# Norm epsilon, negation and mean-square scaling moved from VectorE to GpSimd, MLP weights loaded after the first columns, b1 of graph 0 added by TensorE, and new instruction orders, in a four-layer graph network

### Which function is being tuned?

```python
h = jnp.maximum(_layernorm(x, axis=-1), 0.0)
x = x + _L0_gnn_ref(h, adj, ...)      # and so for L1, L2, L3

# L0: MLP
agg = epsilon * x + jnp.einsum('bnm,bmd->bnd', adjacency, x)
h = jnp.einsum('bnd,dh->bnh', agg, W1) + b1
h = jax.nn.silu(_rmsnorm(h, rms_weight))
out = jnp.einsum('bnh,hd->bnd', h, W2) + b2
# L1
h = layer_norm(x, ln_gamma, ln_beta)
agg = jnp.einsum('bij,bjh->bih', adj, h)
conv = agg @ W_rel + b_rel + h @ W_root
return x + jax.nn.relu(conv)
# L2
return adj @ (x @ weight) + bias
# L3, five times, A = (adj != 0)
m = h @ weight[l]
agg = jnp.einsum('bij,bid->bjd', A, m)
h = _gru_cell(agg, h, w_ih, w_hh, b_ih, b_hh)
```

### Which lines change?

1. Layer norms: the epsilon addition and the negation of the mean are made by GpSimd right before its power; the RMS norm's scaling by 1/H and its epsilon too.
2. Graph 0: b1 is added by TensorE. Two matmuls of a 128x128 matrix of 1/128 with b1's high and low part open each MLP bank, the eight additions on VectorE fall away for this graph, the square reads the bank, and the normalisation writes the tile straight from it. Four banks are used in place of three. The two parts and the matrix are made by ScalarE (one copy) and VectorE (two operations).
3. W1, W2, b1 and the RMS weight are loaded on SyncE's queue behind graph 0's last column, no longer on ScalarE's at the start.
4. All engines get new orders; the lists have fewer warming matmuls. The head of TensorE's list, old and new:

```diff
 PE_HEAD = [
-    "0 eps 0, 0 warm 2, 0 gather 0 0 0, 0 warm 2, 0 gather 0 0 1, 0 eps 1, 0 gather 0 1 0",
-    "0 gather 0 1 1, 0 gather 0 0 2, 0 gather 0 1 2, 0 gather 0 0 3, 0 gather 0 1 3, 0 warm 2",
-    "0 mlp1 0, 0 mlp1 1, 0 mlp1 2, 0 mlp1 3, 0 mlp1 4, 0 mlp1 5, 0 mlp1 6, 0 mlp1 7, 0 fold 0",
...
+    "0 eps 0, 0 gather 0 0 0, 0 gather 0 0 1, 0 eps 1, 0 gather 0 1 0, 0 gather 0 0 2",
+    "0 gather 0 1 1, 0 gather 0 0 3, 0 gather 0 1 2, 0 mlp1 0, 0 mlp1 1, 0 mlp1 2, 0 mlp1 3",
+    "0 gather 0 1 3, 0 mlp1 4, 0 mlp1 5, 0 warm 1, 0 mlp1 6, 0 mlp1 7, 0 hidT 0, 0 hidT 1",
...
```

The rest of the diff, without the lists:

```diff
@@ -508,7 +506,9 @@
         ag_hi_done = sem("ag_hi_done", 6)
         ag_lo_done = sem("ag_lo_done", 6)
         hid_done = sem("hid_done", KT)
-        hid_biased = sem("hid_biased", KT)
+        b1_hi_done = sem("b1_hi_done", 0)
+        b1_ready = sem("b1_ready", 0)
+        hid_biased = sem("hid_biased", KT, 0)
         squared = sem("squared", KT)
         mseps_done = sem("mseps_done", KT // 2)
         rrms_done = sem("rrms_done", KT // 2)
@@ -559,8 +559,12 @@
             return (0, 0, None, 1, 0)[j] * parts(f, 1) + c + 1
 
 
+
+        b1_hi, b1_lo, share = h_hi[:, 0:H], h_lo[:, 0:H], h_hi[:, H:H + P]
+
+
         def mlp1_bank(f, t):
-            return bank[t % 3] if f == 0 else P_F[(2, 0, 2, 0, 2, 0, 0, 2)[t]]
+            return bank[(0, 1, 2, 5)[t % 4]] if f == 0 else P_F[(2, 0, 2, 0, 2, 0, 0, 2)[t]]
 
         def hidT_bank(f, t):
             return P_F[1 + t % 2] if f == 0 else P_F[1]
@@ -629,6 +633,14 @@
                 sp.wait_ge(out_done, nth(out_done, g, c + 1))
                 sp.dma_start(out[g, half(c), :].rearrange("(t p) d -> p t d", p=P),
                              xb[:, g % 3, tiles(c), :]).then_inc(out_stored, 16)
+
+            def load_mlp_weights(f):
+
+                sp.dma_start(raw[:, O_W1:O_W1 + H], t_in["W1"]).then_inc(mlp_w_in, 16)
+                sp.dma_start(raw[:, O_W2:O_W2 + HB * D].rearrange("p (b d) -> p b d", b=HB),
+                             t_in["W2"].rearrange("(b p) d -> p b d", p=P)).then_inc(mlp_w_in, 16)
+                for dst, name in ((b1_b, "b1"), (rms_b, "rms")):
+                    sp.dma_start(dst[:, :], t_in[name].partition_broadcast(P)).then_inc(mlp_b_in, 16)
 
             def load_weights(f):
 
@@ -649,7 +661,7 @@
                 load_w(raw[:, R_L:R_L + L * D].rearrange("p (l d) -> p l d", l=L),
                        t_in["WlT"].rearrange("l e d -> e l d"))
 
-            run(SP_HEAD, SP_ORDER, SP_TAIL, {"x": load_x, "weights": load_weights, "cols": load_cols, "rows": load_rows,
+            run(SP_HEAD, SP_ORDER, SP_TAIL, {"x": load_x, "mlpw": load_mlp_weights, "weights": load_weights, "cols": load_cols, "rows": load_rows,
                            "mask": load_mask, "store": store})
             sp.wait_ge(out_stored, nth(out_stored, B, 0))
 
@@ -708,16 +720,23 @@
                 if t == 0:
                     pe.wait_ge(w_lo_done, 1)
                     pe.wait_ge(h_new, nth(h_new, f - 1, 2))
+                if f == 0:
+                    pe.wait_ge(b1_ready, 2)
+                    if t >= 4:
+                        pe.wait_ge(hid_normed, t - 3)
+                    if t % 4 == 3:
+                        pe.wait_ge(ag_lo_done, 1)
+                    pe.matmul(mlp1_bank(f, t)[:, :], share, b1_hi, start=True, stop=False)
+                    pe.matmul(mlp1_bank(f, t)[:, :], share, b1_lo, start=False, stop=False)
                 pe.wait_ge(ag_lo_done, nth(ag_lo_done, f, 1 if t < TC else 2))
                 if f == 0:
-                    if t >= 3:
-                        pe.wait_ge(hid_biased, t - 2)
+                    pass
                 elif t == 7:
                     pe.wait_ge(mlp_biased, nth(mlp_biased, f, 1))
                 elif t >= 2:
                     pe.wait_ge(hid_biased, nth(hid_biased, f, (1, 2, 3, 4, 6)[t - 2]))
                 ns = slice(t * P, (t + 1) * P)
-                product(mlp1_bank(f, t)[:, :], (ag_hi[:, ns], ag_lo[:, ns]), w(O_W1, H), True, True
+                product(mlp1_bank(f, t)[:, :], (ag_hi[:, ns], ag_lo[:, ns]), w(O_W1, H), f > 0, True
                         ).then_inc(hid_done, 1)
 
             def hid_turn(f, t):
@@ -753,7 +772,7 @@
             def mlp_turn(f, v):
                 pe.wait_ge(mlp_biased, nth(mlp_biased, f, v + 1))
                 if f == 0:
-                    pe.wait_ge(ag_lo_done, 1)
+                    pe.wait_ge(hid_normed, KT)
                 else:
                     pe.wait_ge(hidT_lo_done, nth(hidT_lo_done, f, min(2 * v + 4, KT)))
                 pe.wait_ge(x1_done, nth(x1_done, f, v))
@@ -878,7 +897,7 @@
 
                 if l == 0:
                     pe.wait_ge(other_w_in, N_OTHER)
-                    pe.wait_ge(hid_biased, KT)
+                    pe.wait_ge(hid_normed, KT)
                 elif l >= 3:
                     pe.wait_ge(w_lo_done, l)
                 pe.matmul(bank[l % 3][:, 0:G3], raw[:, R_L + l * D:R_L + (l + 1) * D],
@@ -900,11 +919,6 @@
         @block.scalar
         def _(act):
             act.dma_start(col(EPSC), t_in["epsilon"].partition_broadcast(P)).then_inc(eps_in, 16)
-            act.dma_start(raw[:, O_W1:O_W1 + H], t_in["W1"]).then_inc(mlp_w_in, 16)
-            act.dma_start(raw[:, O_W2:O_W2 + HB * D].rearrange("p (b d) -> p b d", b=HB),
-                          t_in["W2"].rearrange("(b p) d -> p b d", p=P)).then_inc(mlp_w_in, 16)
-            for dst, name in ((b1_b, "b1"), (rms_b, "rms")):
-                act.dma_start(dst[:, :], t_in[name].partition_broadcast(P)).then_inc(mlp_b_in, 16)
 
             act.wait_ge(ident_done, 3)
             act.activation(squares[:, 0:8], neghalf[:, :], ACT.Sigmoid)
@@ -960,9 +974,14 @@
                 act.activation(ag_hi[:, half(c)], P_F[c][:, :], ACT.Copy).then_inc(ag_hi_done, 1)
 
             def square(f, t):
-                act.wait_ge(hid_biased, nth(hid_biased, f, t + 1))
+                if f == 0:
+                    act.wait_ge(hid_done, t + 1)
+                    src = mlp1_bank(f, t)[:, :]
+                else:
+                    act.wait_ge(hid_biased, nth(hid_biased, f, t + 1))
+                    src = hid_tile(f, t)
                 act.wait_ge(squared, nth(squared, f, t))
-                act.activation(squares[:, :], hid_tile(f, t), ACT.Square,
+                act.activation(squares[:, :], src, ACT.Square,
                                accum_out=ssq[:, t:t + 1]).then_inc(squared, 1)
 
             def sigmoid(f, t):
@@ -1045,6 +1064,11 @@
                 act.activation(gn_hi[:, tiles(c), :],
                                P_T[c][:, :].rearrange("p (t d) -> p t d", d=D), ACT.Copy,
                                scale=HSCALE).then_inc(gn_hi_done, 1)
+
+            def b1_rows(f):
+
+                act.wait_ge(mlp_b_in, 32)
+                act.activation(b1_hi, b1_b[:, :], ACT.Copy).then_inc(b1_hi_done, 1)
 
             def weights_hi(f, k):
 
@@ -1066,7 +1090,7 @@
                 "square": square, "sigmoid": sigmoid, "hidT": hidT_hi, "mlp2": mlp_bias,
                 "turn1": y1_hi, "conv": conv_bias, "h0n": h0_nodes_hi, "h0T": h0,
                 "agg": arrived_hi, "r": sig_r, "z": sig_z, "1-z": one_minus_z, "n": tanh_n,
-                "hT": nodes_hi, "weights": weights_hi})
+                "hT": nodes_hi, "weights": weights_hi, "b1": b1_rows})
 
 
         @block.vector
@@ -1089,22 +1113,17 @@
                 last.then_inc(bn_done[i], 1)
 
             def norm_var(f, j, c):
-                i, ts = SET[j], part(f, c)
+                i = SET[j]
                 dve.wait_ge(bn_done[i], nth(bn_done[i], f, measured(f, j, c)))
                 for t in part_tiles(f, c):
                     last = dve.bn_aggr(meanvar[i][:, t, :], stats[i][:, t, :])
                 last.then_inc(meanvar_done[i], 1)
-                dve.wait_ge(meanvar_done[i], nth(meanvar_done[i], f, measured(f, j, c)))
-                dve.tensor_scalar(vareps[i][:, ts].unsqueeze(2), meanvar[i][:, ts, 1:2], EPS_LN, None,
-                                  ALU.add).then_inc(vareps_done[i], 1)
-                if j != 2:
-                    dve.tensor_scalar(negmean[i][:, ts].unsqueeze(2), meanvar[i][:, ts, 0:1], -1.0, None,
-                                      ALU.mult).then_inc(negmean_done[i], 1)
 
             def norm_centre(f, c):
 
                 if c == 0:
                     dve.wait_ge(other_w_in, N_OTHER)
+                dve.wait_ge(meanvar_done[3], nth(meanvar_done[3], f, measured(f, 2, c)))
                 for t in part_tiles(f, c):
                     last = dve.scalar_tensor_tensor(cb[:, t, :], ca[:, t, :], meanvar[3][:, t, 0:1],
                                                     gamma_b[:, :], ALU.subtract, ALU.mult)
@@ -1143,25 +1162,31 @@
                                   ALU.subtract).then_inc(ag_lo_done, 1)
 
             def mlp1_bias(f, t):
-                if t == 0:
-                    dve.wait_ge(mlp_b_in, 32)
+
```

(48 more changed lines are left out.)

### What did one profiled run look like?

One profiled execution on the slowest core, in us unless ns is written; L12 is line 12 of the kernel. 1 busy time (PEld: TensorE's weight loads), 2 busy tenths in 40 slices (PEclk: granted clock), 3 DMA queues, 4 the chain that ended last, 5 costly groups with the idle time before them and its releaser, 6 DMA issues.

```text
span 1195.8 us, 17382 instructions
## 1 busy us (share of the span) xinstructions
PE 1145.8 (96%) x5750; PEld 835.7 (70%) x5750; DVE 884.1 (74%) x2020; ACT 687.2 (57%) x1263; POOL 521.2 (44%) x522
## 2 busy tenths in 40 slices
PE   5788999999999999999999999999999999998997
PEld 4676677777777776786777777777767767676554
DVE  5978678598777887688785987778876868855545
ACT  5537564566647575475655766375754856544443
POOL 1633564345541475325652355424653146523332
PEclk9999999999999999999999999999999999999999
DMA  9235200171003500045000620026000430000000
GB/s 316 72 106 180 67 1 2 39 238 41 2 1 114 190 15 1 1 154 164 1 1 25 215 78 1 1 92 209 18 1 1 150 97 1 1 1 19 1 1 18
DMA packets 40056, 78.76 MB, mean 66 GB/s; under 512 B 4768, under 2 KB 23200, under 8 KB 39968
## 3 DMA queue, kind: packets, MB, share of 16 engines
q1 hardware_dynamic: 38864, 76.60, 19.7%
q10 hardware_dynamic: 1104, 1.05, 0.3%
HBM read 73.44 MB, written 4.19 MB: 65 GB/s over the span
## 4 chain that ended last, share of the span: by engine, by line
PE 85%; DVE 8%; ACT 3%; issue 2%; DMA 1%; POOL 0%; SPq 0%; DVEq 0%; ACTq 0%
PE bank L811 21%; PE bank L663 19%; PE bank L665 18%; PE bank L664 18%; PE bank L669 7%; DVE stats L1088 1%; PE bank L679 1%; DMA adj_rows<-in_adj_dram 1%; DVE gru_work L1225 1%; DMA adj_rows<-in_adjT_dram 1%; DVE edges L1130 1%; DVE gn_lo L1237 1%; DVE gru_work L1218 1%; ACT gru_work L1030 0%; DVE h L1232 0%
## 5 line engine op out<-in xcount | busy, mean ns | idle before, releaser
L1327 POOL TENSOR_TENSOR gru_work<-gru_work,h 128x512 f32<-128x512 f32 x80 | 104.6, 1308 | 371.3 <-ACT gru_work L1030 371.3
L811 PE MATMUL bank<-edges,gn_hi 128*128 128x512 fp8e4 x640 | 244.0, 381 | 3.9 <-DVE gn_lo L1237 3.8
L811 PE MATMUL bank<-edges,gn_lo 128*128 128x512 fp8e4 x640 | 242.8, 379 | 0.0
L663 PE MATMUL bank<-adjT_hi,fn_hi 128*128 128x512 f32 x384 | 157.4, 410 | 4.0 <-DVE adjT_lo L1136 1.6
L665 PE MATMUL bank<-adjT_lo,fn_hi 128*128 128x512 f32 x384 | 150.4, 392 | 0.0
L664 PE MATMUL bank<-adjT_hi,fn_lo 128*128 128x512 f32 x384 | 150.0, 391 | 0.0
L1300 POOL TENSOR_TENSOR rstd<-vareps,neghalf 128x4 f32<-128x4 f32 (+1 forms) x90 | 96.9, 1077 | 110.8 <-DVE vareps L1098 109.6
L811 PEld LDWEIGHTS bank<-edges,gn_hi 128*128 128x128 f16 x640 | 62.5, 98 | 89.0 <-issue 27.7
L1335 POOL TENSOR_TENSOR h_lo<-h,h_hi 128x512 fp32r<-128x512 f32 x80 | 113.7, 1421 | 6.7
L663 PE MATMUL bank<-h_hi,w_hi 128*128 128x512 f32 x240 | 104.2, 434 | 5.3 <-DVE gn_lo L1237 3.4
L811 PEld LDWEIGHTS bank<-edges,gn_lo 128*128 128x128 f16 x640 | 62.9, 98 | 61.5 <-issue 0.3
(11 more groups left out here) (130 smaller groups left out, 2699.5 us busy)
## 6 DMA issues: line engine op xcount, KB each, us to landing
adj_rows<-in_adj_dram SPq DMA_DIRECT2D x64, 512.0 KB, 3.6
adj_cols<-in_adjT_dram SPq DMA_DIRECT2D x58, 512.0 KB, 3.7
xb<-in_x_dram SPq DMA_DIRECT2D x16, 256.0 KB, 5.1
out_dram<-xb SPq DMA_DIRECT2D x16, 256.0 KB, 3.0
hid<-in_adjT_dram SPq DMA_DIRECT2D x2, 512.0 KB, 11.2
gru_work<-in_W_dram ACTq DMA_DIRECT2D x2, 256.0 KB, 6.3
adj_rows<-in_adjT_dram SPq DMA_DIRECT2D x1, 512.0 KB, 8.1
sig_or_convT<-in_adjT_dram SPq DMA_DIRECT2D x1, 512.0 KB, 12.1
```

The costliest lines, as they stand in the source:

```text
L663: pe.matmul(ps, wh, mh, start=start, stop=False)
L811: last = pe.matmul(P_S[c][:, :], piece[:, m, :], edges[:, g % 2, m, half(c)], start=(m == 0 and piece is gn_hi), stop=(m == KT - 1 and pie ...
L1327: pool.tensor_tensor(z_t[:, c, :], z_t[:, c, :], h[:, half(c)], ALU.mult).then_inc(old_part_done, 1)
```

### How fast was the old version?

| | before |
|---|---|
| time, median of 3 | 1198.52 us (1198.12 to 1201.11) |
| profiled execution | 1197.59 us, span 1195.8 us |
| granted TensorE clock | 0.997 |
| PE (TensorE) busy | 1145.8 us, 96%, 5750 matmuls |
| DVE (VectorE) busy | 884.1 us, 74% |
| ACT (ScalarE) busy | 687.2 us, 57% |
| POOL (GpSimd) busy | 521.2 us, 44% |
| chain that ended last | PE 85%, DVE 8%, ACT 3%, issue 2%, DMA 1% |

### Faster or slower?

The kernel needs nearly the same time, 0.33% more.

The kernel became slower: 1202.95 us (median of 9 runs, 1201.78 to 1203.85) against 1198.52 us (9 runs, 1197.79 to 1201.11). The ratio is 1.0033, 95% interval 1.0023 to 1.0043. The profiled execution took 1203.85 us, its span is 1202.0 us, 6.2 us more than the span before.

The account below looks back on a forecast made before the run. The prediction took TensorE to bound most of the span, so only graph 0's head could gain: 5 us from VectorE's relief plus 2 us from earlier columns, 7 us less, giving 1191.5 us, range 1183.5 to 1199.

Parts of the forecast that it names:

- Tail and middle: nothing: Middle and tail: no gain counted, since TensorE is busy 746.38 of 750 us from 300 to 1050 us.
- The norm chains neither shorten nor grow much: Norm chains on GpSimd: about 0.24 us per small operation, beside a queue with slack, leaves their length nearly unchanged.
- The price per operation: GpSimd: each small operation moved there was forecast to cost about 0.24 us.
- The rival of the prediction: Seven graphs: 34 us of operations ahead of GpSimd's powers, 40% (some 13 us) felt by TensorE, 1205 us; slower 0.10.
- The head's gain: Graph 0, which runs alone: the whole gain was to come from there, 7 us less.
- half of the 10.6 us taken off VectorE: Head: about 11.6 us of VectorE operations removed, less about 1 us preparing b1; 5 us reach the end.
- 2 us of the earlier start: First 15 us: MLP weights loaded behind the columns bring these up to 3 us sooner, 2 us counted.
- at most 3.6 us: Middle, 300 to 1050 us: new orders can win no more than TensorE's idle time, 3.6 us.
- the mean of 0.67 us: Head: four mean-square scalings of 0.671 us each, 2.7 us, taken off VectorE.

### Why was the prediction wrong?

It forecast 7 us less; the kernel took 4.4 us more (1202.95 against 1198.52 us, ratio 1.0033, 1.0023 to 1.0043).

**The main cause.** Epsilon and negation of the layer norms now stand in GpSimd's queue, in the chain that TensorE waits for. Put on GpSimd alone, with every list as before, they made the kernel 14.7 us slower (1213.48 against 1198.79 us), and a steady middle stage took 142.2 us and not 140.3. In each of six stages TensorE then waited 0.8 us for the second layer norm, where it had not waited at all. With the new head in place, moving all small operations of the later stages back to VectorE, in the lists of before, took 1210.93 to 1202.29 us, and there this wait was gone. The new orders and the faster start give back about ten of these microseconds, not all.

**Where the 4.4 us are left.** The new head, with its operations on GpSimd and everything behind it as before, already took 3.3 us more than the kernel before (1202.29 against 1198.94 us). Behind the head the placement costs 8.6 us (1202.29 to 1210.93 us) and the new orders win 8.0 back (1210.93 to 1202.95 us), which leaves under 1 us. How the head's 3.3 us divide between placement, orders, b1 and the later weights stays open. The placement is shown to be what costs in the lists of before only: after the whole change, epsilon and negation back on VectorE made the kernel slower still, 1207.90 us.

**"Tail and middle: nothing" is the step that failed.** The prediction read that TensorE is busy 746 of 750 us in the middle and concluded that nothing done to VectorE or GpSimd matters there. That bounds a gain, not a loss. Busy TensorE meant that the other engines' chains were just short enough. Before, the second layer norm's result was ready 0.4 us ahead of TensorE (478.77 and 479.19 us). The moved operations stand on GpSimd for 0.6 us ahead of one power (two of them) and for 0.4 us ahead of the next (one), and with them alone on GpSimd TensorE waited 0.8 us there. After the whole change it waits 0.9 us, but 0.6 us of it stay when the operations go back to VectorE, probably because the new VectorE list puts another step ahead of the norm's centring. These waits are under half of the 1.9 us that a stage lost by the placement alone; 0.5 us more is a wait for a column's low part, and the rest is open.

**"The norm chains neither shorten nor grow much" failed with it.** The price per operation was a little low: forecast 0.24 us, measured 0.32 to 0.36 us on average (median 0.23 us), with some 0.08 us between one and the next. The larger error was to compare prices and not places. On VectorE the epsilon addition ran while GpSimd was still busy with the state's split or the skip addition; on GpSimd, which takes its queue in order, it can't start before they end, although its input has long been there. The rival of the prediction named this mechanism: 34 us of added operations, of which 40% or 13 us would be felt, 1205 us. With the lists of before the placement cost 14.7 us, close to that size; but the 40% came from no row, and 4.0 of the 14.7 us were lost by graph 0's first state (120.42 against 116.43 us), where the prediction summed over seven of the eight graphs, so that the match is in part luck. The measured 1202.95 us lies nearer to this rival, which was given a chance of 0.10, than to the forecast.

**The head's gain was there and was lost.** The prediction let half of the 10.6 us taken off VectorE reach the end, and 2 us of the earlier start, 7 us in all. TensorE did begin 1.7 us earlier (first wait 11.1 and not 12.8 us), and VectorE was busy 21.9 and not 28.2 us from 30 to 60 us. The copy of the first half of graph 0's last aggregate came 4.2 us earlier. But at the first state of graph 0, at 116 us, the two kernels are level, and the first stage takes 3.3 us more (142.9 against 139.6). The new head with a middle wholly as before took 1202.29 against 1198.94 us. So the head is worth a loss of 3.3 us, where 7 us of gain were forecast. Where the lead goes between 98 and 117 us is seen in the chain of waits after:

```profile
110.20 3.44 DMA adj_cols<-in_adjT_dram
...
113.66 1.07 ACT adjT_hi L937
...
115.90 0.69 DVE edges L1149
```

Graph 1's next column can be loaded only when VectorE has split the one that stands in the buffer. Before, the chain from 108 to 116 us was TensorE's own gather; now it runs through VectorE, this load and ScalarE's copy, and none of its steps between 99 and 117 us is GpSimd's, although GpSimd was busy 13.2 of the 15 us from 105 us on. With epsilon and negation back on VectorE and the new lists kept, the first stage ended at the same time (259.25 and 259.12 us), so in these lists the loss ahead of 260 us isn't undone by the placement. Which order makes it, and whether the later load of the weights or b1's matmuls have a part in it, was not isolated.

**Orders belong to a placement.** The prediction gave the new orders at most 3.6 us and no risk. With epsilon and negation on GpSimd, the lists and head of before took 1213.48 and the new ones 1202.95 us; with them on VectorE, the lists of before took 1198.5 and the new ones 1207.90 us. (Both of the new ones also have the scaling on GpSimd, b1 on TensorE and the later weights.) Each set of lists is best with its own placement, and the pair before is the better pair.

**The clock** fell to half for 3.4 us in the new head. With 15 more warming steps (two matmuls each) it stayed up, the head was 0.6 us faster at 98 us, and the kernel took 1204.11 us: no gain.

### What carries over to other kernels?

A bounding engine that is 99% busy tells that nothing is to be won beside it, not that nothing can be lost: look for the slack of each chain that feeds it (here 0.4 us) and set against it what a move adds (here 0.6 and 0.4 us, and TensorE waited 0.8 us per stage). When an operation moves to an engine that executes in order, ask what stands ahead of it in that queue at the moment when its input is ready; an idle share of 56% doesn't say that the engine is free then. Lists of steps that were written for one placement are part of it: time a moved operation in the old lists too, since a gain or loss of new lists hides what the move itself does.

### What did the runs show of the hardware?

Small operations of VectorE and GpSimd hold each other up. Before the change, the epsilon addition of 128x4 took VectorE 0.17 us as a rule and up to 1.07 us while GpSimd worked. The one at 473.78 us took 0.88 us and ended at 474.66 us, when GpSimd's skip addition, which had begun at 473.35 us, ended at 474.63. After the change, GpSimd's product of 128x2 took 1.02 us where 0.2 us is usual; it ended at 113.15 us, when VectorE's subtraction of two SBUF tiles, which had begun 0.26 us before it, ended at 113.10 us. GpSimd's and VectorE's timelines after:

```profile
112.13 1.02 POOL L1338 TENSOR_TENSOR nmr<-negmean,rstd 128x2 f32<-128x2 f32 x1
```

```profile
111.87 1.23 DVE L1155 TENSOR_TENSOR adjT_lo<-adj_cols,adjT_hi 128x1024 fp32r<-128x1024 f32 x1 [0.30 <-ACT adjT_hi L937]
```

The Trainium skill, SBUF — State Buffer, section "Who interferes with whom", states that the two engines share a port pair, that a VectorE instruction with two SBUF inputs contends with a GpSimd instruction that reads SBUF, and that issue order decides which of them waits. The second case agrees with it. The same section states that a tensor_scalar of VectorE can contend when it runs in one of the two-port modes; the epsilon addition has one SBUF input, and whether it ran in such a mode no view here shows.

So a part of the mean of 0.67 us that the prediction took for the mean-square scaling on VectorE in the head was waiting: two of the four took over 1.1 us and ended with a GpSimd product, and undisturbed one takes 0.16 us. The work taken off VectorE was smaller than its busy time.
